# The scaling of the one-hot slot rows split off into the macro hots, and small preparation work moved to POOL

## The chip, the cores and the metric
The kernel runs on one core of a Trainium2 chip. The metric is the device time of one launch in microseconds (us). TensorE is called PE, its weight load PEld, VectorE DVE, ScalarE ACT, GpSimd POOL and SyncE SP, as in the profile.

## What is computed
One layer of a graph network with a residual and a normalisation over 50000 nodes of 64 features, 25000 edges of 64 features. `dst` is sorted, `src` is not.

```python
in_agg = jax.ops.segment_sum(edge_feat, receivers, num_segments=N_NODES)   # receivers = dst
out_agg = jax.ops.segment_sum(edge_feat, senders, num_segments=N_NODES)    # senders = src
upd_in = jnp.concatenate([in_agg, out_agg, node_feat], axis=1)
hcat = jax.nn.relu(upd_in @ W1 + b1)
x = _layernorm(x + hcat @ W2 + b2)
```

## The kernel before
The nodes are cut into 98 macros of 512 nodes and each macro into three bins; 294 bins in all. The loop at the end of the kernel takes two macros (a pair) per step, 49 steps. In each it gathers, for each of six bins, up to 128 edges by their sender and 128 by their receiver, turns them into sums by node with a matmul against a one-hot (L884), and runs the two layers (L895, L901, L914) and the normalisation on them. The gather by sender is an indirect DMA from POOL (L450) that needs, for each bin and each of its 128 slots, the row of the edge that belongs there.

Before the loop stands a preparation that finds these rows, since `src` isn't sorted. The edges lie in 196 tiles of 128 edges, one tile for each column of a [128, 196] layout.
- L497 to L508 (DVE): the macro, bin and third of each edge. The bins and macros are also written to memory and read back, broadcast over partitions, as `mates` (L342) and `room_b` (L345).
- L514 (DVE): one-hots. `code_hot` has 12 columns for each edge, `macro_hot` (in `room_a`) 98 columns for each edge, in seven parts of 28 tiles. Two tiles lie interleaved, element by element.
- L837 (PE): counts by macro and code for each tile, into five banks of PSUM; ACT copies each bank out (L748) once `counted` says so.
- L529 to L540 (DVE): seven small operations. Five are for the receivers: the cast of the sorted `dst` to `ends`, the difference `fall`, `next_below` and `row_hot` by comparison with the first node of each bin, and the reduction of `fall`. Two cast the number of each edge's row to a 16-bit pattern and then to `row_value`, the f16 value with these bits as f32 (FIRST_BITS = 1024 keeps it a normal number).
- L545 to L554 (DVE): the rank of each edge among the 32 edges of its group that share its bin.
- L560 (DVE): scans over the counts; they wait for all five copies of ACT.
- L565 (DVE): the broadcast macros are compared with the partition's number, in four parts; PE looks the counts up with them (L853), bank by bank; DVE picks one code for each edge (L571, L575) and adds up `slot` (L578).
- L587 (DVE): for each of the 196 tiles one instruction makes a [128, 384] row in f16: zero but in the column of the edge's slot, where the edge's row value stands. Fourteen such tiles are a chunk; there are four buffers for chunks, and chunk c waits for `inverted` of chunk c - 4.
- L861 (PE): three matmuls for each tile multiply these by `macro_hot` and add up in one bank, which then holds for each slot and bin the row's value. ACT copies it (L750), DVE turns the bits to row numbers (L603), and with `slots_ready` POOL starts the gathers.
- L592 to L619 (DVE) and L844 to L846, L867, L870 (PE): where each bin's edges start in the sorted order of the receivers, and whether the input fits the slots.

The order of the work is that of the instructions of each engine's block; semaphores tie the engines together. The heart of L587 is:

```python
made = nc.vector.tensor_scalar(by_slot[c % SLOT_BUFFERS][:, n, :], slot_count[:], slot[:, t:t + 1], row_value[:, t:t + 1], ALU.is_equal, ALU.mult)
```

Of the kernel before, what the change touches and what calls it, by code (L numbers as in the profile page):

```python
# [4 lines left out]
ALU = mybir.AluOpType  # L5
ACT = mybir.ActivationFunctionType
F32 = mybir.dt.float32
F16 = mybir.dt.float16
I32 = mybir.dt.int32
U16 = mybir.dt.uint16  # L10
AX_X = mybir.AxisListType.X

P = 128
# [5 lines left out]
MACROS = 98  # L19
# [5 lines left out]
ET = -(-N_EDGES // P)  # L25
E_PAD = ET * P
TP = ET // 2
# [22 lines left out]
BANKS = [(lo, min(lo + PER_BANK, ET)) for lo in range(0, ET, PER_BANK)]  # L50
HOT_TILES = 28
HOT_CHUNKS = ET // HOT_TILES
CHUNK = 14
CHUNKS = ET // CHUNK
SLOT_BUFFERS = 4
# [9 lines left out]
def gnn_kernel(nc, x, x_cols, src, src_cols, src_tiles, dst, dst_next, rows, rows_tiled, w1, b1, w2, b2, out):  # L65
# [3 lines left out]
    with ExitStack() as ctx:  # L69
        def sb(name, shape, dt=F32):  # L70
            return ctx.enter_context(nc.sbuf_tensor(name, shape, dt))
# [4 lines left out]
        def sem(name):  # L76
            return ctx.enter_context(nc.semaphore(name))
# [10 lines left out]
        slot_count = sb("slot_count", [P, SLOTS], F16)  # L88
        row_i = sb("row_i", [P, ET], I32)
        row_16 = sb("row_16", [P, ET], U16)  # L90
        row_value = sb("row_value", [P, ET])
# [23 lines left out]
        slot = sb("slot", [P, ET])  # L115
        slot_bits = sb("slot_bits", [P, BINS], F16)
        slot_row = sb("slot_row", [P, BINS], I32)


        room_a = sb("room_a", [P, TP * MACROS * 2], F16)  # L120
        macro_hot = room_a[:].rearrange("p (s h r) -> p s h r", s=TP, r=2)
        room_b = sb("room_b", [P, E_PAD], F16)
        edge_macro = room_b
        by_slot = [room_b[:, n * CHUNK * SLOTS:(n + 1) * CHUNK * SLOTS].rearrange("p (t c) -> p t c", t=CHUNK) for n in range(SLOT_BUFFERS)]
# [2 lines left out]
        ends_i = sb("ends_i", [P, 2, ET], I32)  # L127
        ends = sb("ends", [P, 2, ET])
# [97 lines left out]
        macro_hot_made = sem("macro_hot_made")  # L226
        counted = sem("counted")
        counts_kept = sem("counts_kept")
        group_chain = sem("group_chain")
        edge_hot_made = sem("edge_hot_made")  # L230
        upto_made = sem("upto_made")
# [194 lines left out]
        def _(pool):  # L426
# [12 lines left out]
            pool.wait_ge(consts, 12)  # L439
            nc.gpsimd.affine_select(out=ident[:], in_=ident[:], compare_op=ALU.not_equal, fill=1.0, base=0, pattern=[[-1, P]], channel_multiplier=1).then_inc(consts, 1)  # L440
            nc.gpsimd.iota(node_order[:], [[1, 8], [8, BIN_WIDE]], base=0, channel_multiplier=0, allow_small_or_imprecise_dtypes=True).then_inc(consts, 1)
            for b in range(2):
                nc.gpsimd.iota(base[b][:], [[MACRO, 2], [BIN_NODES, THIRDS]], base=b * PAIR, channel_multiplier=0, allow_small_or_imprecise_dtypes=True).then_inc(consts, 1)

# [40 lines left out]
        def _(dve):  # L485
# [38 lines left out]
                hots(macro_hot[:, at], by_two(macro_16[:, 1, :])[:, at], MACROS).then_inc(macro_hot_made, 1)  # L524


            dve.wait_ge(ends_in, 2 * 16)
            dve.wait_ge(consts, 12)
            nc.vector.tensor_copy(ends[:], ends_i[:]).then_inc(ends_chain, 1)  # L529
            dve.wait_ge(ends_chain, 1)  # L530
            nc.vector.tensor_tensor(fall[:], ends[:, 0, :], ends[:, 1, :], ALU.subtract).then_inc(ends_chain, 1)
            nc.vector.tensor_scalar(next_below[:], bin_first[:], ends[:, 1, ET - 1:ET], None, ALU.is_gt).then_inc(ends_chain, 1)
            dve.wait_ge(ends_chain, 3)
            nc.vector.scalar_tensor_tensor(out=row_hot[:], in0=bin_first[:], scalar=ends[:, 0, 0:1], in1=next_below[:], op0=ALU.is_gt, op1=ALU.subtract).then_inc(rows_hot, 1)
            nc.vector.tensor_reduce(worst[:, 0:1], fall[:], AX_X, ALU.max).then_inc(ends_chain, 1)


            nc.vector.tensor_copy(row_16[:], row_i[:]).then_inc(row_chain, 1)
            dve.wait_ge(row_chain, 1)
            nc.vector.tensor_copy(row_value[:], row_16[:].bitcast(F16)).then_inc(row_chain, 1)  # L540


            dve.wait_ge(mates_in, QUADS * 16)
            dve.wait_ge(rows_made, 2)
            nc.vector.tensor_tensor(same, mate_bins, by_two(bin_16[:, 1, :]).unsqueeze(2).to_broadcast([P, TP, 32, 2]), ALU.is_equal).then_inc(group_chain, 1)  # L545
# [19 lines left out]
                nc.vector.tensor_scalar(edge_macro[0:MACROS, part], edge_macro[0:MACROS, part], part_0[0:MACROS, 0:1], None, ALU.is_equal).then_inc(edge_hot_made, 1)  # L565


            for n, (lo, hi) in enumerate(BANKS):
                tiles = slice(lo // 2, hi // 2)
                dve.wait_ge(looked_up, n + 1)  # L570
                nc.vector.tensor_tensor(  # L571
                    picked[:, lo:hi, :].rearrange("p (s r) c -> p s r c", r=2), rank_banks[n][:, 0:(hi - lo) * CODES].rearrange("p (s r c) -> p s r c", r=2, c=CODES),
                    code_hot[:, tiles, :, :].rearrange("p s c r -> p s r c"), ALU.mult).then_inc(picked_made, 1)
                dve.wait_ge(picked_made, n + 1)
                nc.vector.tensor_reduce(rank_upto[:, lo // 2:hi // 2, :].rearrange("p s r -> p (s r)"), picked[:, lo:hi, :], AX_X, ALU.add).then_inc(rank_chain, 1)  # L575
# [1 line left out]
            dve.wait_ge(group_chain, 8)  # L577
            nc.vector.tensor_tensor(slot[:], rank_upto[:].rearrange("p s r -> p (s r)"), slot_base[:], ALU.add).then_inc(rank_chain, 1)  # L578
            dve.wait_ge(rank_chain, len(BANKS) + 1)
            dve.wait_ge(row_chain, 2)  # L580

            for c in range(CHUNKS):
                if c >= SLOT_BUFFERS:
                    dve.wait_ge(inverted, c - SLOT_BUFFERS + 1)
                for n in range(CHUNK):
                    t = c * CHUNK + n
                    made = nc.vector.tensor_scalar(by_slot[c % SLOT_BUFFERS][:, n, :], slot_count[:], slot[:, t:t + 1], row_value[:, t:t + 1], ALU.is_equal, ALU.mult)  # L587
                made.then_inc(by_slot_made, 1)

            dve.wait_ge(rows_picked, THIRDS)  # L590
# [6 lines left out]
                nc.vector.scalar_tensor_tensor(out=start_col[:, c:c + 1], in0=smaller_count[:, c:c + 1], scalar=start_banks[c][0:MACROS, ET:ET + 1], in1=start_banks[c][0:MACROS, ET + 1:ET + 2], op0=ALU.mult, op1=ALU.add).then_inc(start_chain, 1)  # L597
            dve.wait_ge(upto_made, THIRDS)
            dve.wait_ge(ends_chain, 4)
            nc.vector.tensor_reduce(worst[0:MACROS, 1:2], upto[:, :, ET - 1], AX_X, ALU.max).then_inc(ends_chain, 1)  # L600

            dve.wait_ge(slot_bits_made, 1)
# [4 lines left out]
            dve.wait_ge(verdict_chain, 2)  # L607
            nc.vector.tensor_scalar(window_start[:], first_edge[0:1, 0:BINS], float(E_PAD - P), 1.0, ALU.min, ALU.add).then_inc(windows_ready, 1)
            nc.vector.tensor_tensor(sizes[:], first_edge[0:1, 1:BINS + 1], first_edge[0:1, 0:BINS], ALU.subtract).then_inc(verdict_chain, 1)
            dve.wait_ge(ends_chain, 5)  # L610
            nc.vector.scalar_tensor_tensor(out=worst[:, 2:3], in0=worst[:, 1:2], scalar=float(-P), in1=worst[:, 0:1], op0=ALU.add, op1=ALU.max).then_inc(worst_ready, 1)
            dve.wait_ge(verdict_chain, 3)
            nc.vector.tensor_reduce(verdict[:, 0:1], sizes[:], AX_X, ALU.max).then_inc(verdict_chain, 1)
# [129 lines left out]
        @block.scalar  # L743
        def _(act):
            nc.scalar.preload_act_table(ACT.Sqrt)
            for n, (lo, hi) in enumerate(BANKS):
                act.wait_ge(counted, n + 1)
                nc.scalar.copy(counts[:, :, lo:hi], rank_banks[n][0:MACROS, 0:(hi - lo) * CODES].rearrange("p (t c) -> p c t", c=CODES)).then_inc(counts_kept, 1)  # L748
            act.wait_ge(inverted, CHUNKS)
            nc.scalar.copy(slot_bits[:], ps_slots).then_inc(slot_bits_made, 1)  # L750
            act.wait_ge(weights_in, 5 * 16)
# [76 lines left out]
        def _(pe):  # L828
            def tile_of(hots, t):
                return hots[:, t // 2, :, t % 2]  # L830
# [24 lines left out]

            for c in range(CHUNKS):
                pe.wait_ge(by_slot_made, c + 1)
                for n in range(CHUNK):
                    t = c * CHUNK + n
                    for j in range(THIRDS):  # L860
                        mm = nc.tensor.matmul(ps_slots[:, j * MACROS:(j + 1) * MACROS], by_slot[c % SLOT_BUFFERS][:, n, j * P:(j + 1) * P], tile_of(macro_hot, t), start=t == 0 and j == 0, stop=t == ET - 1, skip_group_check=True)  # L861
                mm.then_inc(inverted, 1)

            pe.wait_ge(start_chain, 2 * THIRDS + 1)
# [134 lines left out]
```

## Time and profile before
| | us |
|---|---|
| median of three timed runs | 587.66 (587.14 to 588.83) |
| the profiled execution, in all | 586.31 |
| its span in the trace | 584.5 |
| DVE busy in it | 460.0 |
| PE busy in it | 510.9 |

The mean granted clock of PE in the profiled execution is 0.97. Busy times are read against the span; an average over the span mixes the preparation with the loop, so the two are read apart, by the chain of waits, the timelines and the windows. The time outside the span, 1.8 us, belongs to no instruction.

### The profile page before, as it was taken

The page shows a single profiled execution, that of the slowest core. Times are in us where ns is not written, and L with a number is a line of the kernel's source. Part 1 is how long each engine was busy: PE and PEld are TensorE (multiplying, and loading weights), DVE is VectorE, ACT ScalarE, POOL GpSimd, SP SyncE. Part 2 cuts the span into 40 slices and gives each one's busy share as a digit, 9 for nine tenths or more (in the row PEclk, how much of TensorE's full clock was granted, in tenths as well). Part 3 has the DMA queues.
Part 4 walks back from the last instruction along what each step waited for, and adds up shares of the span by engine and source line. Part 5 has one row for each costly group of instructions (what it writes and reads, how often), then busy time and mean ns, then how long its engine had stood idle before and what let it go on. Part 6 is the DMA issues. An engine that isn't in the chain of part 4 may idle for free.

```text
span 584.5 us, 15141 instructions
## 1 busy us (share of the span) xinstructions
PE 510.9 (87%) x4926; PEld 295.8 (51%) x4926; DVE 460.0 (79%) x1835; ACT 305.6 (52%) x644; POOL 311.2 (53%) x314
## 2 busy tenths in 40 slices
PE   2933565539999999999999999999999999999992
PEld 2923565425554555555555555555554555545550
DVE  7999999736877778788787787877878778787773
ACT  0100000004676766767667676676666766667665
POOL 2000000277777767676676766767667666676200
PEclk9999979759999999999999999999999999999997
DMA  4980000033555555545555555555455545555411
GB/s 106 243 246 2 1 3 1 14 58 79 137 134 143 127 137 131 127 138 119 139 129 127 138 120 138 137 120 136 119 140 133 131 130 121 135 140 124 122 63 40
DMA packets 75699, 66.19 MB, mean 113 GB/s; under 512 B 50600, under 2 KB 51624, under 8 KB 75144
## 3 DMA queue, kind: packets, MB, share of 16 engines
q1 hardware_dynamic: 59200, 43.12, 28.2%
q0 software_dynamic: 9408, 9.80, 10.9%
q10 hardware_dynamic: 7056, 12.85, 6.0%
q8 instruction: 16, 0.26, 0.2%
q14 instruction: 19, 0.16, 0.1%
HBM read 52.78 MB, written 12.95 MB: 112 GB/s over the span
## 4 chain that ended last, share of the span: by engine, by line
PE 77%; DVE 19%; issue 1%; DMA 1%; ACT 1%; POOL 0%; SPq 0%; POOLq 0%; DVEq 0%
PE ps_hid L901 29%; PE ps_agg L884 16%; PE ps_hid L895 16%; PE ps_y L914 15%; DVE room_b L587 10%; DVE room_a L514 2%; DVE room_b L565 1%; DVE upto L560 1%; DVE mates L550 1%; DVE mates L547 1%; DVE mates L545 1%; DVE rank_upto L575 1%; DVE mates L633 1%; DMA rows_t<-rows_tiled_dram,slot_row 0%; DVE picked L571 0%
## 5 line engine op out<-in xcount | busy, mean ns | idle before, releaser
L450 POOL DMA_INDIRECT rows_t<-rows_tiled_dram,slot_row x294 | 306.9, 1044 | 233.8 <-DVE slot_row L603 107.8
L901 PE MATMUL ps_hid<-agg,w 64*128 64x512 f32 x784 | 176.4, 589 | 0.0
L756 ACT ACTIVATE room_c<-ps_hid,b 128x1024 f32<-128x1024 f32 x98 | 109.2, 1114 | 119.9 <-PE ps_hid L901 119.9
L775 ACT ACTIVATE y_t<-res,shift,rstd 128x64 f32<-128x64 f32 x392 | 135.4, 434 | 0.9 <-DVE shift L674 0.9
L901 PEld LDWEIGHTS ps_hid<-agg,w 64*128 64x128 f32 x784 | 75.9, 187 | 92.3 <-issue 92.3
L895 PE MATMUL ps_hid<-x_T,w 64*128 64x512 f32 x392 | 97.4, 615 | 0.0
L914 PE MATMUL ps_y<-room_c,w 128*32 128x256 f32 x1568 | 95.0, 382 | 0.2 <-ACT room_c L756 0.2
L633 DVE TENSOR_SCALAR mates<-node_order,local 128x176 f32<-128x176 f32 x300 | 70.1, 308 | 1.1 <-DVE local L629 0.3
L672 DVE RECIPROCAL rstd<-std 128x8 f32<-128x8 f32 x49 | 9.9, 203 | 76.0 <-ACT std L767 73.3
L633 DVE TENSOR_SCALAR hot<-node_order,local 128x176 f32<-128x176 f32 x288 | 67.3, 309 | 0.8
L914 PEld LDWEIGHTS ps_y<-room_c,w 128*32 128x32 f32 x1568 | 45.8, 109 | 38.6 <-issue 12.8
L884 PE MATMUL ps_agg<-mates,rows_t 128*64 128x168 f32 (+1 forms) x600 | 50.5, 319 | 12.3 <-DVE mates L633 12.3
L861 PE MATMUL ps_y<-room_a,room_b 128*128 128x98 f16 x588 | 35.6, 229 | 27.9 <-DVE room_b L587 27.9
L884 PEld LDWEIGHTS ps_agg<-mates,rows_t 128*64 128x64 f32 x600 | 42.0, 140 | 31.2 <-issue 30.8
L587 DVE TENSOR_SCALAR room_b<-slot_count,slot,row_value 128x384 f16<-128x384 f16 x196 | 56.9, 371 | 0.0
L658 DVE BATCH_NORM_STATS2 stats<-res 128x6 f32<-128x64 f32 x392 | 54.5, 212 | 1.7
L895 PEld LDWEIGHTS ps_hid<-x_T,w 64*128 64x128 f32 x392 | 33.7, 186 | 43.2 <-issue 43.2
L761 ACT COPY agg<-ps_agg 128x512 f32<-128x512 f32 x49 | 28.7, 586 | 46.4 <-PE ps_agg L884 46.4
L861 PEld LDWEIGHTS ps_y<-room_a,room_b 128*128 128x128 f16 x588 | 33.2, 110 | 30.3 <-DVE room_b L587 30.3
L884 PEld LDWEIGHTS ps_agg<-hot,rows_t 128*64 128x64 f32 x576 | 39.0, 137 | 18.4 <-issue 18.2
L884 PE MATMUL ps_agg<-hot,rows_t 128*64 128x168 f32 (+1 forms) x576 | 47.0, 312 | 0.0
L750 ACT CAST slot_bits<-ps_y 128x294 f16<-128x294 f32 x1 | 0.4, 404 | 83.3 <-PE ps_y L861 83.3
(106 smaller groups left out, 334.1 us busy)
## 6 DMA issues: line engine op xcount, KB each, us to landing
x_T<-x_cols_dram SPq DMA_DIRECT2D x49, 256.0 KB, 2.7
x_t<-x_dram SPq DMA_DIRECT2D x49, 256.0 KB
out_dram<-y_t ACTq DMA_DIRECT2D x49, 256.0 KB, 2.1
rows_t<-rows_dram SPq DMA_DIRECT2D x294, 32.5 KB
room_b<-macro_flat SPq DMA_DIRECT2D x4, 1200.5 KB
rows_t<-rows_tiled_dram,slot_row POOLq DMA_INDIRECT x294
mates<-bin_flat SPq DMA_DIRECT2D x4, 392.0 KB, 6.2
w<-w_dram SPq DMA_DIRECT2D x2, 192.0 KB, 25.5
```

The lines of the kernel that those rows point to most:

```text
L450: nc.gpsimd.indirect_dma_start(out=rows_t[m % 3][:, 0, t, :], out_offset=None, in_=rows_tiled[:, :], in_offset=bass.IndirectOffsetOnAxis(a ...
L587: made = nc.vector.tensor_scalar(by_slot[c % SLOT_BUFFERS][:, n, :], slot_count[:], slot[:, t:t + 1], row_value[:, t:t + 1], ALU.is_equal, ...
L633: made = nc.vector.tensor_scalar(hot[b][:, side, t, :], node_order[:].rearrange("p n i -> p (n i)"), local[b][:, side, t:t + 1], None, ALU ...
L658: last = nc.vector.bn_stats(stats[b][:, n, :], res[b][:, n, :])
L756: nc.scalar.activation(hid[:, c, :], ps_hid[c][:].rearrange("p a n -> p (a n)"), ACT.Relu, bias=b_1[:, c:c + 1]).then_inc(relu_done, 1)
L761: nc.scalar.copy(agg[:, 0, :], ps_agg[1][:]).then_inc(in_copied, 1)
L775: last = nc.scalar.activation(y_t[b][:, n, :], res[b][:, n, :], ACT.Identity, bias=shift[b][:, n:n + 1], scale=rstd[b][:, n:n + 1])
L861: mm = nc.tensor.matmul(ps_slots[:, j * MACROS:(j + 1) * MACROS], by_slot[c % SLOT_BUFFERS][:, n, j * P:(j + 1) * P], tile_of(macro_hot, t ...
L884: mm = nc.tensor.matmul(nodes, rows_t[i % 3][:, side, t, 0:D], moving, start=True, stop=True)
L895: nc.tensor.matmul(ps_hid[c][:, a, :], w_1[feats, 2, c * P:(c + 1) * P], x_T[b][feats, :], start=True, stop=False, skip_group_check=True)
L901: mm = nc.tensor.matmul(ps_hid[c][:, a, :], w_1[feats, part, c * P:(c + 1) * P], agg[feats, part, :], start=False, stop=part == 1, skip_gr ...
L914: mm = nc.tensor.matmul(ps_y[b][q * SLICE:(q + 1) * SLICE, f * 256:(f + 1) * 256], w_2[:, c, f * SLICE:(f + 1) * SLICE], units[:, q // 2, ...
```

## The change
L587 only compares: the row's value is no longer multiplied in. Instead it is multiplied into the macro hots, in place, behind the counts: ACT does it for the first 140 tiles, one instruction for each tile with `row_value` as its scale, nine tiles behind each of the first four copies of the counts and the rest behind the fifth; DVE does the last 56 tiles with one tensor_tensor between L565 and the look-ups. PE's matmuls of L861 read the multiplied hots and wait, chunk by chunk, for ACT's or DVE's part. The receivers' cast, difference and comparisons and the two casts of the row numbers move from DVE to POOL, ahead of POOL's `base` iotas; `row_hot` takes two operations there instead of one fused one. The reduction of `fall` stays on DVE but moves behind the start columns. Of the diff, all that does something is here:

```diff
@@ -50,6 +50,8 @@
 BANKS = [(lo, min(lo + PER_BANK, ET)) for lo in range(0, ET, PER_BANK)]
 HOT_TILES = 28
 HOT_CHUNKS = ET // HOT_TILES
+ROWS_BY_ACT = 5 * HOT_TILES
+BETWEEN = 9
 CHUNK = 14
 CHUNKS = ET // CHUNK
 SLOT_BUFFERS = 4
@@ -117,8 +119,10 @@
         slot_row = sb("slot_row", [P, BINS], I32)
         room_a = sb("room_a", [P, TP * MACROS * 2], F16)
         macro_hot = room_a[:].rearrange("p (s h r) -> p s h r", s=TP, r=2)
+        macro_row = macro_hot
         room_b = sb("room_b", [P, E_PAD], F16)
         edge_macro = room_b
         by_slot = [room_b[:, n * CHUNK * SLOTS:(n + 1) * CHUNK * SLOTS].rearrange("p (t c) -> p t c", t=CHUNK) for n in range(SLOT_BUFFERS)]
@@ -226,6 +230,8 @@
         macro_hot_made = sem("macro_hot_made")
         counted = sem("counted")
         counts_kept = sem("counts_kept")
+        rows_by_act = sem("rows_by_act")
+        macro_row_made = sem("macro_row_made")
         group_chain = sem("group_chain")
         edge_hot_made = sem("edge_hot_made")
         upto_made = sem("upto_made")
@@ -439,6 +445,22 @@
             pool.wait_ge(consts, 12)
             nc.gpsimd.affine_select(out=ident[:], in_=ident[:], compare_op=ALU.not_equal, fill=1.0, base=0, pattern=[[-1, P]], channel_multiplier=1).then_inc(consts, 1)
             nc.gpsimd.iota(node_order[:], [[1, 8], [8, BIN_WIDE]], base=0, channel_multiplier=0, allow_small_or_imprecise_dtypes=True).then_inc(consts, 1)
+            pool.wait_ge(consts, 13)
+            nc.gpsimd.tensor_copy(row_16[:], row_i[:]).then_inc(row_chain, 1)
+            pool.wait_ge(row_chain, 1)
+            nc.gpsimd.tensor_copy(row_value[:], row_16[:].bitcast(F16)).then_inc(row_chain, 1)
+            pool.wait_ge(ends_in, 2 * 16)
+            nc.gpsimd.tensor_copy(ends[:], ends_i[:]).then_inc(ends_chain, 1)
+            pool.wait_ge(ends_chain, 1)
+            nc.gpsimd.tensor_tensor(fall[:], ends[:, 0, :], ends[:, 1, :], ALU.subtract).then_inc(ends_chain, 1)
+            nc.gpsimd.tensor_scalar(next_below[:], bin_first[:], ends[:, 1, ET - 1:ET], None, ALU.is_gt).then_inc(ends_chain, 1)
+            nc.gpsimd.tensor_scalar(row_hot[:], bin_first[:], ends[:, 0, 0:1], None, ALU.is_gt).then_inc(ends_chain, 1)
+            pool.wait_ge(ends_chain, 4)
+            nc.gpsimd.tensor_tensor(row_hot[:], row_hot[:], next_below[:], ALU.subtract).then_inc(rows_hot, 1)
             for b in range(2):
                 nc.gpsimd.iota(base[b][:], [[MACRO, 2], [BIN_NODES, THIRDS]], base=b * PAIR, channel_multiplier=0, allow_small_or_imprecise_dtypes=True).then_inc(consts, 1)
@@ -524,22 +546,6 @@
                 hots(macro_hot[:, at], by_two(macro_16[:, 1, :])[:, at], MACROS).then_inc(macro_hot_made, 1)
-            dve.wait_ge(ends_in, 2 * 16)
-            dve.wait_ge(consts, 12)
-            nc.vector.tensor_copy(ends[:], ends_i[:]).then_inc(ends_chain, 1)
-            dve.wait_ge(ends_chain, 1)
-            nc.vector.tensor_tensor(fall[:], ends[:, 0, :], ends[:, 1, :], ALU.subtract).then_inc(ends_chain, 1)
-            nc.vector.tensor_scalar(next_below[:], bin_first[:], ends[:, 1, ET - 1:ET], None, ALU.is_gt).then_inc(ends_chain, 1)
-            dve.wait_ge(ends_chain, 3)
-            nc.vector.scalar_tensor_tensor(out=row_hot[:], in0=bin_first[:], scalar=ends[:, 0, 0:1], in1=next_below[:], op0=ALU.is_gt, op1=ALU.subtract).then_inc(rows_hot, 1)
-            nc.vector.tensor_reduce(worst[:, 0:1], fall[:], AX_X, ALU.max).then_inc(ends_chain, 1)
-            nc.vector.tensor_copy(row_16[:], row_i[:]).then_inc(row_chain, 1)
-            dve.wait_ge(row_chain, 1)
-            nc.vector.tensor_copy(row_value[:], row_16[:].bitcast(F16)).then_inc(row_chain, 1)
             dve.wait_ge(mates_in, QUADS * 16)
             dve.wait_ge(rows_made, 2)
             nc.vector.tensor_tensor(same, mate_bins, by_two(bin_16[:, 1, :]).unsqueeze(2).to_broadcast([P, TP, 32, 2]), ALU.is_equal).then_inc(group_chain, 1)
@@ -565,6 +571,14 @@
                 nc.vector.tensor_scalar(edge_macro[0:MACROS, part], edge_macro[0:MACROS, part], part_0[0:MACROS, 0:1], None, ALU.is_equal).then_inc(edge_hot_made, 1)
+            dve.wait_ge(row_chain, 2)
+            dve.wait_ge(counted, len(BANKS))
+            late = slice(ROWS_BY_ACT // 2, TP)
+            nc.vector.tensor_tensor(
+                macro_row[:, late], macro_hot[:, late],
+                by_two(row_16[:].bitcast(F16))[:, late].unsqueeze(2).to_broadcast([P, TP - ROWS_BY_ACT // 2, MACROS, 2]), ALU.mult).then_inc(macro_row_made, 1)
             for n, (lo, hi) in enumerate(BANKS):
                 tiles = slice(lo // 2, hi // 2)
                 dve.wait_ge(looked_up, n + 1)
@@ -577,14 +591,13 @@
             dve.wait_ge(group_chain, 8)
             nc.vector.tensor_tensor(slot[:], rank_upto[:].rearrange("p s r -> p (s r)"), slot_base[:], ALU.add).then_inc(rank_chain, 1)
             dve.wait_ge(rank_chain, len(BANKS) + 1)
-            dve.wait_ge(row_chain, 2)
             for c in range(CHUNKS):
                 if c >= SLOT_BUFFERS:
                     dve.wait_ge(inverted, c - SLOT_BUFFERS + 1)
                 for n in range(CHUNK):
                     t = c * CHUNK + n
-                    made = nc.vector.tensor_scalar(by_slot[c % SLOT_BUFFERS][:, n, :], slot_count[:], slot[:, t:t + 1], row_value[:, t:t + 1], ALU.is_equal, ALU.mult)
+                    made = nc.vector.tensor_scalar(by_slot[c % SLOT_BUFFERS][:, n, :], slot_count[:], slot[:, t:t + 1], None, ALU.is_equal)
                 made.then_inc(by_slot_made, 1)
             dve.wait_ge(rows_picked, THIRDS)
@@ -597,6 +610,7 @@
                 nc.vector.scalar_tensor_tensor(out=start_col[:, c:c + 1], in0=smaller_count[:, c:c + 1], scalar=start_banks[c][0:MACROS, ET:ET + 1], in1=start_banks[c][0:MACROS, ET + 1:ET + 2], op0=ALU.mult, op1=ALU.add).then_inc(start_chain, 1)
             dve.wait_ge(upto_made, THIRDS)
             dve.wait_ge(ends_chain, 4)
+            nc.vector.tensor_reduce(worst[:, 0:1], fall[:], AX_X, ALU.max).then_inc(ends_chain, 1)
             nc.vector.tensor_reduce(worst[0:MACROS, 1:2], upto[:, :, ET - 1], AX_X, ALU.max).then_inc(ends_chain, 1)
             dve.wait_ge(slot_bits_made, 1)
@@ -607,7 +621,7 @@
             dve.wait_ge(verdict_chain, 2)
             nc.vector.tensor_scalar(window_start[:], first_edge[0:1, 0:BINS], float(E_PAD - P), 1.0, ALU.min, ALU.add).then_inc(windows_ready, 1)
             nc.vector.tensor_tensor(sizes[:], first_edge[0:1, 1:BINS + 1], first_edge[0:1, 0:BINS], ALU.subtract).then_inc(verdict_chain, 1)
-            dve.wait_ge(ends_chain, 5)
+            dve.wait_ge(ends_chain, 6)
             nc.vector.scalar_tensor_tensor(out=worst[:, 2:3], in0=worst[:, 1:2], scalar=float(-P), in1=worst[:, 0:1], op0=ALU.add, op1=ALU.max).then_inc(worst_ready, 1)
             dve.wait_ge(verdict_chain, 3)
             nc.vector.tensor_reduce(verdict[:, 0:1], sizes[:], AX_X, ALU.max).then_inc(verdict_chain, 1)
@@ -743,9 +757,19 @@
         @block.scalar
         def _(act):
             nc.scalar.preload_act_table(ACT.Sqrt)
+            def rows_in_hots(lo, hi):
+                for t in range(lo, hi):
+                    put = nc.scalar.activation(macro_row[:, t // 2, :, t % 2], macro_hot[:, t // 2, :, t % 2], ACT.Identity, scale=row_value[:, t:t + 1])
+                    if (t + 1) % CHUNK == 0:
+                        put.then_inc(rows_by_act, 1)
             for n, (lo, hi) in enumerate(BANKS):
                 act.wait_ge(counted, n + 1)
                 nc.scalar.copy(counts[:, :, lo:hi], rank_banks[n][0:MACROS, 0:(hi - lo) * CODES].rearrange("p (t c) -> p c t", c=CODES)).then_inc(counts_kept, 1)
+                if n == 0:
+                    act.wait_ge(row_chain, 2)
+                rows_in_hots(n * BETWEEN, (n + 1) * BETWEEN if hi < ET else ROWS_BY_ACT)
             act.wait_ge(inverted, CHUNKS)
             nc.scalar.copy(slot_bits[:], ps_slots).then_inc(slot_bits_made, 1)
             act.wait_ge(weights_in, 5 * 16)
@@ -855,10 +879,14 @@
             for c in range(CHUNKS):
                 pe.wait_ge(by_slot_made, c + 1)
+                if (c + 1) * CHUNK <= ROWS_BY_ACT:
+                    pe.wait_ge(rows_by_act, c + 1)
+                else:
+                    pe.wait_ge(macro_row_made, 1)
                 for n in range(CHUNK):
                     t = c * CHUNK + n
                     for j in range(THIRDS):
-                        mm = nc.tensor.matmul(ps_slots[:, j * MACROS:(j + 1) * MACROS], by_slot[c % SLOT_BUFFERS][:, n, j * P:(j + 1) * P], tile_of(macro_hot, t), start=t == 0 and j == 0, stop=t == ET - 1, skip_group_check=True)
+                        mm = nc.tensor.matmul(ps_slots[:, j * MACROS:(j + 1) * MACROS], by_slot[c % SLOT_BUFFERS][:, n, j * P:(j + 1) * P], tile_of(macro_row, t), start=t == 0 and j == 0, stop=t == ET - 1, skip_group_check=True)
                 mm.then_inc(inverted, 1)
             pe.wait_ge(start_chain, 2 * THIRDS + 1)
```

## Rows read from the trace of the kernel before
**Rows 1.** The page's first line and its chain, shares by engine.
```profile
span 584.5 us, 15141 instructions
...
PE 77%; DVE 19%; issue 1%; DMA 1%; ACT 1%; POOL 0%; SPq 0%; POOLq 0%; DVEq 0%
```
**Rows 2.** The chain in order of time: start us, us, what.
```profile
19.73 0.29 DVE ends L529
...
21.91 3.43 DVE mates L545
...
52.08 56.89 DVE room_b L587 x196
```
**Rows 3.** DVE's timeline: start, us, line, operation, out<-in, count, idle before.
```profile
4.42 0.65 DVE L498 TENSOR_SCALAR room_c<-src_i 128x588 int32<-128x588 int32 x1
...
5.49 0.46 DVE L501 TENSOR_SCALAR room_c<-room_c 128x588 f32<-128x588 int32 x1
...
38.37 7.11 DVE L565 TENSOR_SCALAR room_b<-room_b,part 98x6272 f16<-98x6272 f16 x4
...
111.61 0.32 DVE L603 TENSOR_SCALAR slot_row<-slot_bits 128x294 int32<-128x294 uint16 x1 [0.25 <-ACT slot_bits L750]
...
123.03 2.91 DVE L633 TENSOR_SCALAR mates<-node_order,local 128x176 f32<-128x176 f32 x12
...
130.87 2.82 DVE L633 TENSOR_SCALAR hot<-node_order,local 128x176 f32<-128x176 f32 x12
```
**Rows 4.** One line each: count, duration ns min/median/max, first and last start, forms.
```profile
L508 DVE TENSOR_SCALAR third_slots<-room_c x1: 254/254/254, 7.7 to 7.7; 128x196 f32<-128x196 f32 x1
...
L565 DVE TENSOR_SCALAR room_b<-room_b,part x4: 1826/1844/1846, 38.4 to 43.6; 98x6272 f16<-98x6272 f16 x4
...
L587 DVE TENSOR_SCALAR room_b<-slot_count,slot,row_value x196: 367/372/379, 52.1 to 108.6; 128x384 f16<-128x384 f16 x196
...
L633 DVE TENSOR_SCALAR mates<-node_order,local x300: 292/303/520, 123.0 to 558.1; 128x176 f32<-128x176 f32 x150
```
**Rows 5.** ACT's timeline: the first and last copy of the counts, and two ACTIVATEs.
```profile
14.57 0.58 ACT L748 COPY room_c<-ps_hid 98x504 f32<-98x504 f32 x1 [12.49 <-PE ps_hid L837]
...
27.40 0.44 ACT L748 COPY room_c<-ps_agg 98x336 f32<-98x336 f32 x1 [1.75 <-PE ps_agg L837]
...
145.12 0.29 ACT L767 ACTIVATE std<-var_d,eps 128x8 f32<-128x8 f32 x1
...
146.96 2.76 ACT L775 ACTIVATE y_t<-res,shift,rstd 128x64 f32<-128x64 f32 x8
```
**Rows 6.** PE's timeline: the last look-up, and a slow and a fast chunk.
```profile
46.68 0.90 PE L853 MATMUL ps_agg<-upto,room_b 98*128 98x12 f16 x28
...
84.69 3.61 PE L861 MATMUL ps_y<-room_a,room_b 128*128 128x98 f16 x42 [1.14 <-DVE room_b L587]
88.74 2.10 PE L861 MATMUL ps_y<-room_a,room_b 128*128 128x98 f16 x42 [0.44 <-DVE room_b L587]
```
**Rows 7.** POOL's timeline: generators of constants, and the first gather.
```profile
2.23 0.29 POOL L430 IOTA row_i<- 128x196 int32 x1
...
3.17 0.47 POOL L436 IOTA slot_count<- 128x384 f16 x1
...
4.13 0.62 POOL L441 IOTA node_order<- 128x176 f32 x1
...
112.88 1.44 POOL L450 DMA_INDIRECT rows_t<-rows_tiled_dram,slot_row  x1 [107.75 <-DVE slot_row L603]
```
**Rows 8.** Windows: start:end, length, busy PE PEld DVE ACT POOL, clock, DMA, GB/s.
```profile
84.00:88.00 4.00, 3.31 (x41) 3.32 (x42) 4.00 (x15) 0.00 (x0) 0.00 (x0) 0.50 0.02 4
...
126.00:584.00 458.00, 447.86 (x3920) 236.47 (x3920) 346.89 (x1555) 301.17 (x637) 296.55 (x285) 0.99 0.50 123
```
**Rows 9.** Line L342, the mates' four transfers: issues, and time to landing.
```profile
L342 SPq DMA_DIRECT2D mates<-bin_flat x4: 332/422/424, 9.9 to 11.2; - x4
...
DMA to landing us min/median/max: 4.0/6.2/8.5
```

## The prediction, made blind
> **What bounds the kernel now.** I read the page first: shares of busy time and the chain that ended last. PE carries 77% of the chain and DVE 19%, and the DVE part names lines of the preparation [rows 1]. Then the chain in order of time and the windows, which split the run in two. Up to the slots at 111.6 us the chain runs almost wholly on DVE [rows 2, 3]; from 126 us on it is PE's, the loop over 49 pairs of macros, in which this change touches nothing. So what is asked is by how much the end of the preparation moves; the loop is carried along with it, at PE busy 447.9 of 458 us and a granted clock of 0.99 before and, I assume, after [rows 8].
>
> Within the preparation the chain gives the blocks: the hots by macro up to 19.7 us, small operations up to 21.9, the rank among mates, the scans, the compares of L565 from 38.4 us, the look-ups, then L587 alone: 196 instructions from 52.08 us, 56.89 us long, half of the preparation [rows 2, 3]. In L587 DVE waits for nobody, and PE needs only 2.1 us of each chunk of 14 (14 x 0.290 = 4.06 us) where its clock is full [rows 6].
>
> **L587 loses its second operation and with it one per-partition operand.** This is the main term. The interval now is 56.89/196 = 0.290 us, for a duration of 0.372 [rows 2, 4]. What does one operand less bring? L565 and L633 are compares with one such operand, at 6272 f16 elements in 1.844 us and 176 f32 elements in 0.303 us [rows 4]. If an f32 element takes twice an f16 one, these give 1.541 us for 5920 f16 elements, 0.260 ns each, and 0.211 us of fixed cost. L508, without an operand of this kind, takes 0.254 for 196 f32 elements, so 0.152 fixed; L587 has 0.372 - 0.100 = 0.272 fixed [rows 4]. The three steps are even: 0.06 us for each operand. The new duration is then 0.311. For the interval there are three routes. L587's less 0.061: 0.229. L633's twelve in a row take 2.82 us where they are least disturbed, (2.82 - 0.303)/11 = 0.229, plus 0.008 for the longer row: 0.237; the first twelve, 2.91 us, give 0.245 [rows 3]. L565's (7.11 - 1.844)/3 = 1.755, less 1.633 of elements, plus 0.100: 0.222 [rows 3]. I take 0.234, between the first and the second, which have the nearest shapes; the ends are 0.222 and 0.245. Term: 196 x (0.234 - 0.290) = **-11.0 us** (-13.4 to -8.9).
>
> **DVE multiplies the last 56 tiles.** One new tensor_tensor of 28 x 98 x 2 = 5488 f16 elements with a broadcast second input, between L565 and the look-ups. L545 has this form at 6272 elements and takes 3.43 us [rows 2]: 3.43 x 5488/6272 = **+3.0 us**. It stands full on DVE's path. Behind it are queued the ten instructions of the look-up; PE, which feeds them, finished its last bank at 47.6 [rows 6], so it now has them all ready and nothing is added. Its own waits are met: PE's last count was there when ACT copied it at 27.4 us [rows 5].
>
> **Seven DVE operations leave their place**, six of them for POOL, where they are seven, and one (the reduction of the falls) for the end of L587. From L529's start to L545's start is 21.91 - 19.73 = 2.18 us [rows 2], so **-2.2 us**. What is next late behind them: the mates' broadcast, four transfers issued from 9.9 to 11.2 us that took 4.0 to 8.5 us to land [rows 9]. The latest fits 11.2 + 8.5 = 19.7 us, just when DVE now asks for it, so at most tenths are lost. The scan of L560, now run from 33.4, the end of L545's block, would start at 31.2 and needs ACT's fifth copy of counts, see below. The macros' broadcast is what L565 reads. No row says when it landed, only that L565 never waited, its last part being read from 43.6 us [rows 4]. Asked for 0.9 us earlier (2.2 less POOL's 1.3, below), it costs 0 to 0.9; I take 0, since all four parts were found in place. The reduction of the falls moves to just ahead of L603, which waited 0.25 us for ACT [rows 3]; L508 took 0.25 us for as many elements [rows 4], so 0 to 0.1 us, and I take 0.05.
>
> **What POOL's work costs DVE.** POOL gets two casts of 196, one of 392, a subtraction of 196, two compares of 294 and a subtraction of 294, in front of its waits for the slots; it waited 107.75 us for the slots [rows 7], and PE wants the result only behind the counts. ACT wants the row values behind its first copy, at 15.2 [rows 5]. So their own length is covered twice over; all of POOL's DMAs are queued far behind. POOL's nearest rows are generators of 196 and 384 elements at 0.29 and 0.47 us [rows 7], 294 lying between at 0.38; by these the seven take 3 x 0.29 + 0.47 + 3 x 0.38 = 2.5 us, and about 3.2 if the two with two inputs take double. But do they hold up DVE, which is the path here? L498 took 0.65 us beside POOL's L441 of 0.62 us; L501, as many elements without it, 0.46 [rows 3, 7]. That is 0.19 us lost beside 0.62, a third, to a POOL operation that only writes. A third of 2.5 is 0.8; all of it is 2.5 to 3.2; nothing is possible too. I take **+1.3 us**, half of 2.5, since the new operations read as well as write.
>
> The Trainium skill speaks against this part: "SBUF — State Buffer", section "Who interferes with whom", says that a DVE instruction with two SBUF inputs is shut out by a GpSimd instruction that reads SBUF, and one in a two-port mode by any, each for the other's whole length. By that rule the term would be the full POOL time; by the rows at L498 a part of it. It is the first rival below, at 3.2.
>
> **ACT puts rows into 140 tiles**, in place, each an ACTIVATE on 98 f16 elements with a scale per partition. Nearest row: L775, 64 elements with two such operands, eight in 2.76 us, (2.76 - 0.434)/7 = 0.332 apart [rows 5]. ACT's rate from L748, (0.58 - 0.44)/168 = 0.83 ns an element [rows 5], adds 34 x 0.83 = 0.028: 0.36 us. If the absent bias costs nothing, L767 (0.29 for 8 elements, one operand) against L775 says about 0.1 less: 0.27 to 0.36; unoverlapped 0.46 is the upper bound. At 0.36 the copies and 9 rows between them end the fifth copy at 15.15 + 4 x (9 x 0.36 + 0.5) + 0.1 = 30.2 us, before the scan's 31.2 + 1.3. The rest, 104 x 0.36, ends at 67.6. PE needs the tenth chunk's rows at about 87. Nothing on the path: **0**; at 0.46 the fifth copy comes at 33.8, 1.3 us late.
>
> **PE's added waits.** Before each of the 14 chunks PE now also waits for ACT's 14 rows or DVE's product; behind that wait are queued that chunk's 42 matmuls. All are long made, so 0. PE's chunk takes 2.1 us at the full clock and 3.61 where the granted clock is 0.5 (the chunk at 84.7, for instance) [rows 6, 8]. DVE's chunk now takes 3.28 us: PE at half clock is slower than DVE by 0.3 us a chunk, but four buffers absorb that, and only what runs at the end counts. The last chunk at full clock costs 2.1 us, at half clock 1.5 us more. I take full.
>
> **Sum.** -11.0 + 3.0 - 2.2 + 1.3 + 0.05 = **-8.8 us**. Against the profiled execution, 584.5 span and 586.31 in all, that gives 575.7 and 577.5. The median of the three timed runs is 587.66, 1.35 above the profiled one; the same step from it gives **578.9 us**, which I forecast.
>
> **Rivals.**
> 1. POOL and DVE shut each other out fully: term 3.2 instead of 1.3, net -6.9, 580.8 us. For it: L498 beside POOL; against: the loss there was a third of POOL's time. 15%.
> 2. PE at half clock becomes the bound of the whole stage: first chunk ready after 3.3 us, then 14 x 3.61 = 50.5, against 45.9 + 2.1: +5.8, net -3.0, 584.7 us. For it: the stretch at 0.50 [rows 8]. Against it: most chunks took 2.1 us as the one at 88.7 does [rows 6]. 5%.
> 3. ACT's rows take 0.46 us and hold up the fifth copy of counts, so the scan: +0 to +1.3, 579.5 us. 4%.
> 4. Slower than before: L587's interval does not follow the operand. If each compare still starts 0.290 us after the last, because a short f16 instruction is bound by issue and drain and not by its operands, the main term is 0 and the rest stands: +3.0 - 2.2 + 1.3 + 0.05 = +2.2, 589.9 us. It decides from an interval of 0.279 upwards (2.2/196 = 0.011 gained). Against it: L633, equally short, already runs at 0.229. 6%. That the change fails to shorten L587 at all is this same case.
>
> My forecast's own case has the remaining 70%.
>
> **Range and chances.** Best corner: -13.4 + 3.0 - 2.2 + 0 = -12.6, 575.1. Worst without rivals 2 and 4: -8.9 + 3.0 - 2.2 + 3.2 + 0.1 + 1.5 (last chunk at half clock) = -3.3, 584.4. I give 575.0 to 584.5, which keeps rivals 1 and 3 and leaves out 2 and 4. A measurement of this kernel can tell about 0.3%, 1.8 us, from no change. Faster: my case and rivals 1 to 3, 0.94 less 0.01 for rival 2 ending within 0.3%: 0.93. Slower: rival 4, of which 0.01 ends within 0.3%: 0.05. Same: 0.02.
>
> **What would show it.** In the profile after: L587's successor at 0.31 us and 0.23 apart, 46 us in all; one product of about 3.0 us behind L565; the hots by macro still ending at 19.7 us, or stretched where POOL's seven operations lie; ACT's rows 0.27 to 0.36 apart and done by 70 us; the first indirect gather at about 104.1 instead of 112.9 [rows 7]; the loop unchanged at 458 us. The prediction is wrong if the compares are over 0.25 apart, if PE waits for ACT's or DVE's rows, or if the loop itself changes.

## The result and the profile after
The changed kernel takes 577.9 us (median, 577.37 to 578.37), the one before 587.4 us beside it; the ratio is 0.9834, 95% interval 0.9814 to 0.9854. That is faster by 1.7%, 9.5 us between the medians. The forecast was 578.9, in a range of 575.0 to 584.5. The profiled execution has a span of 575.3 us in 577.37, against 584.5 in 586.31: 9.2 us less by the span.

The page's first line and the chain, shares by engine, answer to [rows 1]:
```profile
span 575.3 us, 15296 instructions
...
PE 78%; DVE 18%; issue 1%; DMA 1%; ACT 1%; POOL 0%; SPq 0%; POOLq 0%; DVEq 0%
```
The chain in order of time (start us, us, what) answers to [rows 2]:
```profile
10.63 11.09 DVE room_a L536 x7
21.72 3.35 DVE mates L551
...
45.25 2.92 DVE room_a L577
...
54.77 45.02 DVE room_b L600 x196
...
102.44 0.31 DVE slot_row L617
```
The block of compares, L600 now, shrank from 56.89 to 45.02 us. The product L577 is new at 2.92 us. The mates' block starts at 21.72 us where it started at 21.91: of the 2.18 us that the small operations had taken, only 0.19 shows as gained (0.24 by the scans behind them, which start at 33.31 and 33.07).

One line each, as in [rows 4]: the compares, and the rows put in by ACT:
```profile
L600 DVE TENSOR_SCALAR room_b<-slot_count,slot x196: 300/302/320, 54.8 to 99.5; 128x384 f16<-128x384 f16 x196
...
L763 ACT ACTIVATE room_a<-room_a,row_value x140: 390/396/412, 17.0 to 57.8; 128x98 f16<-128x98 f16 x140
```
DVE's timeline ahead of the hots and ahead of the slots, as in [rows 3]:
```profile
4.13 0.72 DVE L519 TENSOR_SCALAR room_c<-src_i 128x588 int32<-128x588 int32 x1 [0.88 <-DMA src_i<-src_tiles_dram]
...
5.82 0.76 DVE L523 TENSOR_SCALAR room_c<-room_c 128x588 f32<-128x588 int32 x1
6.61 1.04 DVE L525 SCALAR_TENSOR_TENSOR room_c<-room_c 128x588 f32<-128x588 int32 x1
7.69 0.96 DVE L528 SCALAR_TENSOR_TENSOR bin<-macro,room_c 128x588 f16<-128x588 f16 x1
...
102.01 0.35 DVE L613 TENSOR_REDUCE worst<-fall 128x1 f32<-128x196 f32 x1
102.27 0.16 DVE L614 TENSOR_REDUCE worst<-upto 98x1 f32<-98x12 f16 x1
102.42 0.32 DVE L617 TENSOR_SCALAR slot_row<-slot_bits 128x294 int32<-128x294 uint16 x1
```
L523 is the old L501: 0.76 us where it took 0.46 [rows 3]. The reduction that was moved fills the 0.25 us in which L603 waited for ACT [rows 3]; L617 follows it without idle time. ACT's and POOL's timelines:
```profile
29.94 0.42 ACT L769 COPY room_c<-ps_agg 98x336 f32<-98x336 f32 x1
30.26 27.91 ACT L763 ACTIVATE room_a<-room_a,row_value 128x98 f16<-128x98 f16 x104
```
```profile
4.49 0.56 POOL L450 CAST row<-row_i 128x196 uint16<-128x196 int32 x1
5.11 0.46 POOL L452 CAST row_value<-row 128x196 f32<-128x196 f16 x1
5.52 0.74 POOL L456 CAST ends<-ends_i 128x392 f32<-128x392 int32 x1
6.35 0.68 POOL L458 TENSOR_TENSOR fall<-ends 128x196 f32<-128x196 f32 x1
7.02 1.54 POOL L459 TENSOR_SCALAR next_below<-bin_first,ends 128x294 f32<-128x294 f32 x1
8.55 1.06 POOL L460 TENSOR_SCALAR row_hot<-bin_first,ends 128x294 f32<-128x294 f32 x1
9.70 1.59 POOL L462 TENSOR_TENSOR row_hot<-row_hot,next_below 128x294 f32<-128x294 f32 x1
...
103.72 1.49 POOL L472 DMA_INDIRECT rows_t<-rows_tiled_dram,slot_row  x1 [92.20 <-DVE slot_row L617]
```
ACT is done with its 140 tiles at 58.2 us, 29 us before PE starts the tenth chunk, at 87.0. The first gather starts at 103.72 us where it started at 112.88 [rows 7], 9.16 us earlier. From there to the span's end it is 471.6 us in both (575.3 - 103.7 and 584.5 - 112.9): the loop only moved.

### The profile page after: what moved, and what is told of

Read it like the earlier page. It is cut to its first block, busy times and chain, and to the rows that moved or that the text cites. A ratio compares the mean times of both kernels' runs of the same rounds, so it can differ in the third digit from the quotient of the medians.

```text
span 575.3 us, 15296 instructions
## 1 busy us (share of the span) xinstructions
PE 506.1 (88%) x4926; PEld 291.6 (51%) x4926; DVE 450.5 (78%) x1830; ACT 342.8 (60%) x784; POOL 314.8 (55%) x321
## 4 chain that ended last, share of the span: by engine, by line
PE 78%; DVE 18%; issue 1%; DMA 1%; ACT 1%; POOL 0%; SPq 0%; POOLq 0%; DVEq 0%
PE ps_hid L929 29%; PE ps_agg L912 16%; PE ps_hid L923 16%; PE ps_y L942 16%; DVE room_b L600 8%; DVE room_a L536 2%; DVE room_b L571 1%; DVE upto L566 1%; DVE mates L556 1%; DVE mates L553 1%; DVE mates L551 1%; DVE rank_upto L589 1%; DVE mates L647 1%; DVE room_a L577 1%; DMA rows_t<-rows_tiled_dram,slot_row 0%
## 5 line engine op out<-in xcount | busy, mean ns | idle before, releaser
L889 PE MATMUL ps_y<-room_a,room_b 128*128 128x98 f16 x588 | 30.7, 213 | 23.1 <-DVE room_b L600 23.1
L600 DVE TENSOR_SCALAR room_b<-slot_count,slot 128x384 f16<-128x384 f16 x196 | 45.0, 304 | 0.0
L889 PEld LDWEIGHTS ps_y<-room_a,room_b 128*128 128x128 f16 x588 | 28.8, 100 | 25.0 <-DVE room_b L600 25.0
L763 ACT ACTIVATE room_a<-room_a,row_value 128x98 f16<-128x98 f16 x140 | 38.1, 397 | 0.0
```

Of the source, the lines that this page charges most:

```text
L763: put = nc.scalar.activation(macro_row[:, t // 2, :, t % 2], macro_hot[:, t // 2, :, t % 2], ACT.Identity, scale=row_value[:, t:t + 1])
```

## The experiments
The kernels were run together with the kernel before. Each one's time is its median; the changed kernel is at 577.9.

**e1: two per-partition operands again.** `one_col` is a column of ones.
```diff
-slot_count[:], slot[:, t:t + 1], None, ALU.is_equal)
+slot_count[:], slot[:, t:t + 1], one_col[:], ALU.is_equal, ALU.mult)
```


> The kernel after the change, but the compare multiplies again, by a column of ones read per partition, so it has two per-partition operands and two operations as before; the result is unchanged. Theory (an operand costs 0.06 us an instruction): duration back to 0.372 us, interval from 0.230 to 0.290, the 196 instructions from 45.0 to 56.9 us, the run 11.9 us over the changed kernel, about 589.8. This is also the price of the blind text's rival 4, slower than before by 2.4 us. Rival (the gain came from elsewhere, such as PE's fuller clock): the run stays near 578.

Measured: 589.21 us (588.78 to 589.81), 1.0043 of the kernel before, interval 1.0028 to 1.0058, so slower than before. The compares took 56.9 us again, 0.372 each. With them stand two rows of DVE's timeline, to which e4 to e6 are compared:
```profile
L600 DVE TENSOR_SCALAR room_b<-slot_count,slot,one_col x196: 362/372/380, 54.5 to 111.0; 128x384 f16<-128x384 f16 x196
...
21.37 3.41 DVE L551 TENSOR_TENSOR mates<-mates,bin 128x6272 f16<-128x6272 f16 x1
...
32.77 5.15 DVE L566 TENSOR_TENSOR_SCAN upto<-room_c 98x784 f16<-98x784 f32 x3
```
That is 11.3 us over the changed kernel by the medians and 11.5 by the spans (586.8 and 575.3), against 11.9 expected; its other work ended 0.3 us earlier, since the mates started at 21.37. The gain and more than the gain lies in this one line. Everything else that the change does, taken together, costs 2.1 us as long as this line isn't made cheaper.

**e2: two operations, one per-partition operand.**
```diff
-slot_count[:], slot[:, t:t + 1], None, ALU.is_equal)
+slot_count[:], slot[:, t:t + 1], 1.0, ALU.is_equal, ALU.mult)
```


> As e1_two_operands, but the second operation multiplies by the constant 1.0 held in the instruction: two operations, one per-partition operand. Theory (the operand is what costs, the operation nothing): interval 0.230 us, the run equal to the changed kernel, about 577.9. Rival (the second operation costs, not the operand): interval 0.290 us and about 589.8 as in e1_two_operands. A split in between, such as 0.26 us, would give 583.8 and make both true in part.

Measured: 577.8 us (576.76 to 578.46).
```profile
L600 DVE TENSOR_SCALAR room_b<-slot_count,slot x196: 306/310/323, 54.5 to 99.2; 128x384 f16<-128x384 f16 x196
```
The 196 instructions start from 54.5 to 99.2 us, 44.7/195 = 0.229 apart, as in the changed kernel. A single one is some 8 ns longer, which its neighbours hide. So the second operation is free here and the second operand read per partition costs the whole 0.060 us.

**e3: all rows by ACT.** The product on DVE is taken out.
```diff
-ROWS_BY_ACT = 5 * HOT_TILES
+ROWS_BY_ACT = ET
...
-            nc.vector.tensor_tensor(
-                macro_row[:, late], macro_hot[:, late],
...
-                if (c + 1) * CHUNK <= ROWS_BY_ACT:
-                    pe.wait_ge(rows_by_act, c + 1)
-                else:
-                    pe.wait_ge(macro_row_made, 1)
+                pe.wait_ge(rows_by_act, c + 1)
```


> ACT puts the rows into all 196 tiles and DVE's product (2.92 us on the chain) is gone. Theory (the product lies in full on DVE's path and ACT has room): ACT done at 30.3 + 160 x 0.268 = 73.2 us, the last chunk wanted at about 96, so 2.9 us less, about 575.0. Rival (ACT becomes the bound, PE waits for its rows, or the copies of counts are late): the run stays at 578 or above, with PE's idle time before the last chunks put down to ACT.

Measured: 575.2 us (573.95 to 575.36), 0.9802 of before, interval 0.9787 to 0.9817. That is 2.7 us under the changed kernel, for the 2.9 forecast. ACT's timeline:
```profile
29.14 42.86 ACT L755 ACTIVATE room_a<-room_a,row_value 128x98 f16<-128x98 f16 x160
98.78 0.40 ACT L766 CAST slot_bits<-ps_y 128x294 f16<-128x294 f32 x1 [26.78 <-PE ps_y L878]
```
ACT is done at 72.0 us and then idles for 26.8. None of PE's waits names it. The product lay in full on the path.

**e4: the small work on DVE, none on POOL.**
```diff
-            nc.gpsimd.tensor_copy(row_16[:], row_i[:]).then_inc(row_chain, 1)
...
+            nc.vector.tensor_copy(row_16[:], row_i[:]).then_inc(row_chain, 1)
...
             dve.wait_ge(src_in, 3 * 16)
...
+            nc.vector.tensor_copy(ends[:], ends_i[:]).then_inc(ends_chain, 1)
...
+            nc.vector.tensor_tensor(fall[:], ends[:, 0, :], ends[:, 1, :], ALU.subtract).then_inc(ends_chain, 1)
...
```


> POOL gets none of the new work. The four operations for the receivers stand on DVE again behind the hots, 1.53 us from L529 to L535 in the profile of before; the two casts of row numbers stand on DVE ahead of its wait for the sources, where it idles 0.9 us. Theory (POOL's work held up DVE by 1.8 us): from the arrival of the sources to the last hot 14.4 us again instead of 16.6 less what the later landing made, hots done at 19.7 to 19.9 us, net -1.8 + 1.5 = -0.3, about 577.6. Rival (the stretch of DVE was not POOL's): hots still done at 21.6 us, and the run 1.5 us over the changed kernel, 579.4.

Measured: 577.38 us (576.66 to 577.52), 0.9834 of before. The two theories lie 1.8 us apart. The median excludes the second, which stood at 579.4, but can't tell the first one's 0.3 us from nothing. The timeline of DVE can:
```profile
9.06 10.56 DVE L526 TENSOR_TENSOR room_a<-count,macro 128x2744 f16<-128x2744 f16 x7
19.55 0.35 DVE L541 CAST ends<-ends_i 128x392 f32<-128x392 int32 x1
...
21.06 3.42 DVE L551 TENSOR_TENSOR mates<-mates,bin 128x6272 f16<-128x6272 f16 x1
```
Without POOL's work the hots are done and the next operation starts at 19.55 us. In e1, e2 and e3, which leave POOL's work as the change has it and in which the sources came as early, the next operation starts at 21.37. So POOL's seven operations cost DVE 1.8 us. The four operations that DVE takes back cost it 1.5. Against this order of the work, moving it to POOL was worth nothing: the mates start at 21.06 us here and at 21.37 there.

**e5: POOL's work for the receivers twice.** The second time goes into a buffer that the loop needs only later; nobody reads the result.
```diff
+            pool.wait_ge(rows_hot, 1)
+            nc.gpsimd.tensor_copy(ends_2, ends_i[:]).then_inc(second_chain, 1)
+            pool.wait_ge(second_chain, 1)
+            nc.gpsimd.tensor_tensor(fall_2, ends_2[:, 0, :], ends_2[:, 1, :], ALU.subtract).then_inc(second_chain, 1)
...
```


> The changed kernel, with POOL's five operations for the receivers done once more behind the first time, into memory that nobody reads. The seven operations of the changed kernel cost DVE 1.8 us by e4_small_work_on_dve. Theory (each POOL operation that meets DVE's hots holds it up for about its own pass over the data): 1.2 to 1.4 us more, hots done near 22.8 us instead of 21.4, the run about 579.2. Rival (only the short operations before the hots were held up, the hots with their long instructions are not): hots done at 21.5 us and the run at 577.9.

Measured: 579.73 us (579.02 to 579.91), 1.8 over the changed kernel.
```profile
9.84 12.35 DVE L550 TENSOR_TENSOR room_a<-count,macro 128x2744 f16<-128x2744 f16 x7
22.12 3.41 DVE L565 TENSOR_TENSOR mates<-mates,bin 128x6272 f16<-128x6272 f16 x1
25.56 3.53 DVE L567 TENSOR_TENSOR mates<-mates,behind 128x6272 f16<-128x6272 f16 x1
29.13 4.68 DVE L570 TENSOR_TENSOR mates<-mates 128x3136 f16<-128x3136 f16 x5
...
34.13 5.15 DVE L580 TENSOR_TENSOR_SCAN upto<-room_c 98x784 f16<-98x784 f32 x3
```
```profile
21.26 5.08 POOL L474 TENSOR_SCALAR hot<-bin_first,hot 128x294 f32<-128x294 f32 x1
26.42 3.35 POOL L476 TENSOR_TENSOR hot<-hot 128x294 f32<-128x294 f32 x1
```
The hots took 12.35 us, for 11.40 in e1 and 10.56 in e4, so they are held up too. That they would be done only at 22.8 was wrong: POOL was slower than expected, its last two operations fell into the mates' block, and took their toll there. At the scan, 34.13 us against 32.77 in e1 with sources 0.1 us earlier, the five have cost 1.5 us, 0.29 each. The 1.8 us of the medians is no measure of this: in the profiled executions the first gather starts only 1.07 us later than in the changed kernel (104.79 and 103.72), with sources 0.33 us earlier, and the loop behind it took 473.2 us for 471.6. Over the nine kernels' traces the loop took 471.4 to 473.2 us, and no run says why. So a step of 1 or 2 us is read from the preparation's timeline here and not from the whole time.

**e6: POOL's work behind the hots.**
```diff
+            pool.wait_ge(macro_hot_made, HOT_CHUNKS)
             pool.wait_ge(ends_in, 2 * 16)
```


> POOL's five operations for the receivers wait until the last hot by macro is made, so they meet DVE's products of 3.4 us over the mates. Theory (the two engines take turns, instruction by instruction, whatever DVE's is): hots done near 20.0 us, but the mates' block longer by what the hots gain, and POOL's operations stretched to about 3.4 us apart, so that PE's start matmuls come after 33 us; the run within 1 us of 577.9. Rival (products of this form do not meet POOL, or far less): 1.2 to 1.5 us gained, 576.5, with POOL's operations at their own 0.5 to 0.8 us.

Measured: 577.32 us (576.60 to 577.66). The timelines of DVE and of POOL:
```profile
19.81 3.42 DVE L552 TENSOR_TENSOR mates<-mates,bin 128x6272 f16<-128x6272 f16 x1
23.27 3.61 DVE L554 TENSOR_TENSOR mates<-mates,behind 128x6272 f16<-128x6272 f16 x1
26.91 5.33 DVE L557 TENSOR_TENSOR mates<-mates 128x3136 f16<-128x3136 f16 x5
```
```profile
19.95 3.65 POOL L457 CAST ends<-ends_i 128x392 f32<-128x392 int32 x1 [14.17 <-DVE room_a L537]
23.69 3.65 POOL L459 TENSOR_TENSOR fall<-ends 128x196 f32<-128x196 f32 x1
27.32 2.56 POOL L460 TENSOR_SCALAR next_below<-bin_first,ends 128x294 f32<-128x294 f32 x1
29.88 1.18 POOL L461 TENSOR_SCALAR row_hot<-bin_first,ends 128x294 f32<-128x294 f32 x1
31.15 0.90 POOL L463 TENSOR_TENSOR row_hot<-row_hot,next_below 128x294 f32<-128x294 f32 x1
```
POOL's cast starts at 19.95 us and ends at 23.60, just behind the end of DVE's product at 23.23; its subtraction, from 23.69, ends at 27.34 behind the next one at 26.88. POOL's operation lasts for the length of a DVE instruction, and DVE pays in the next one: L554 took 3.61 us for 3.43 in e1, and the five of L557 took 5.33 for 4.19, while the gaps between DVE's instructions did not grow. From the start of the first product to the scan it is 12.75 us here and 11.40 in e1 (32.77 - 21.37): 1.35 us for five operations, 0.27 each. So the toll is paid wherever the work meets DVE, and the first theory held in the main. It had two details wrong: only the first two operations were stretched that far, and PE's start matmuls began at 32.1 us, not after 33. The toll of 0.27 is also a mean of unequal parts: instruction by instruction, what DVE loses here is between 0 and 0.50 us. The two casts, which POOL does here ahead of the hots, cost 0.2 us together: from DVE's first source operation to its first product it is 15.92 us here (3.89 to 19.81) and 15.72 in e7 (4.19 to 19.91), where POOL has none of this work. That the run is 0.6 us lower lies within what can be told.

**e7: what the experiments point to.** All rows by ACT; nothing new on POOL; the casts of row numbers ahead of the sources; ACT casts the receivers; the difference and its reduction behind the window starts.
```diff
...
+            act.wait_ge(ends_in, 2 * 16)
+            nc.scalar.copy(ends[:], ends_i[:]).then_inc(ends_chain, 1)
...
```


> What the experiments point to: ACT puts the rows into all 196 tiles; POOL gets no new work; the two casts of row numbers stand in DVE's idle time ahead of the sources; ACT casts the receivers in its idle time; two operations of the receivers, 0.85 us, stand on DVE behind the hots; the difference and its reduction stand on DVE behind the window starts, where it waits 8.4 us for the gathers. Theory: -2.9 (product) -1.8 (POOL) +0.85 against the changed kernel, 3.8 us less: about 574.1. Rival (the gains do not add up, a landing of the mates or of the macros becomes late): 575.2 as in e3_all_rows_by_act or more, with DVE waiting on a DMA ahead of the mates or of L565's compares.

Measured: 574.16 us (573.47 to 575.72), 0.9786 of before, interval 0.9765 to 0.9807. That is 3.7 us under the changed kernel, for 3.8 expected. DVE's timeline:
```profile
3.16 0.59 DVE L503 CAST row<-row_i 128x196 uint16<-128x196 int32 x1
3.78 0.26 DVE L505 CAST row_value<-row 128x196 f32<-128x196 f16 x1
4.19 0.77 DVE L509 TENSOR_SCALAR room_c<-src_i 128x588 int32<-128x588 int32 x1
...
20.75 3.42 DVE L548 TENSOR_TENSOR mates<-mates,bin 128x6272 f16<-128x6272 f16 x1
...
98.67 0.31 DVE L603 TENSOR_SCALAR slot_row<-slot_bits 128x294 int32<-128x294 uint16 x1 [0.40 <-ACT slot_bits L767]
```
Neither the mates nor the macros were late, though asked for 1.2 us earlier than before. Against e3 it gains 1.0 us by the medians and 0.2 by the spans (571.9 and 571.7), a step at the edge of what whole times tell. The preparation shows it: the first gather starts at 99.94 us for 100.52 in e3, though the first sources were used 0.3 us later; together 0.9, where -1.8 + 0.85 had been worked out. The step from the changed kernel is clear.

## Why the prediction was right, and where it was off
The net was forecast at -8.8 us and is -9.2 by the spans. That it is so near is in part luck: the compares gave 0.9 us more than forecast, and POOL's work took 0.5 us more. Point by point:
- **The compares**: -11.0 forecast, -11.87 measured (56.89 - 45.02). The interval is 0.230 us. The first of the three routes, one operand's step off the old interval, gave 0.229; taking 0.234, to lean on L633, was the error. e2 shows that the operand, not the operation, is what costs, as the working had it from the three fixed costs, and e1 shows that no other part of the change brings a gain of this size.
- **The product**: +3.0 forecast, 2.92 measured; e3 shows that it stood wholly on the path.
- **Seven operations off DVE**: -2.2 as read, and nothing behind them came late. e4 and e7 confirm that mates and macros are there in time.
- **POOL's work**: this is the term that was mis-sized, +1.3 forecast and 1.8 measured (21.37 in e1 to e3 less 19.55 in e4). Two things in it were wrong. The seven operations were priced by generators at 2.5 us in all; even the two casts took 0.56 and 0.46 where 0.29 was assumed. And the share was guessed. What the runs show is a toll that is much alike on average: 1.8/7 = 0.26, 1.5/5 = 0.29 and 1.35/5 = 0.27 us for each operation, though DVE's instructions beside them are of 0.5 to 3.4 us. The move to POOL thus gave back 1.8 of its 2.2 us.
- **Rival 1**: its price of 3.2 us did not come, but its mechanism isn't refuted. The rule of the Trainium skill behind it ("SBUF — State Buffer", "Who interferes with whom") agrees with the trace on POOL's side: two of its operations in e6, 3.65 us each, end 0.37 and 0.46 us behind DVE's products. On DVE's side the loss was 0.27 us for each of POOL's operations, in the instruction behind the product. If the two engines shut each other out, this loss is the time that POOL really works, and the rival was priced too high; if they share, it is a part of that time. No run has these operations without DVE beside them, so which of the two it is stays open.
- **ACT**: 0 on the path, as forecast. Its instructions came 27.91/104 = 0.268 us apart, at the lower end of 0.27 to 0.36, and ended at 58.2 us instead of 67.6. This is where the working put it for an absent bias that costs nothing. No run has a bias to compare with, but rival 3, at 0.46, did not come.
- **PE**: no wait for rows. Rival 2 did not come; the last chunk ran at the full clock in all kernels shown.
- **The moved reduction**: 0, the wait of 0.25 us covered it.
- **Sources**: the profiled execution got them at 4.13 us instead of 3.94, which cost 0.19 that has nothing to do with the change (e1 to e3 have them by 4.01).

The sum with the measured terms: -11.87 + 2.92 - 2.18 + 1.82 + 0.19 = -9.1, for -9.16 at the first gather. Rival 4's price was near though it did not come: e1 is the kernel whose interval doesn't fall, and it is slower than before by 2.1 us by the medians and 2.4 at the first gather (115.29 and 112.88), where +2.2 had been worked out.

## What to carry to other kernels
In a loop of many short DVE instructions, count the operands that are read per partition, before the arithmetic: one less was worth 0.06 us each here, and a scale can often be put into the other factor of the matmul, by an engine that idles. Small work that is moved to POOL isn't free for DVE while DVE is the path: compare its toll, 0.27 us for each operation on average here, with what it takes on DVE, and look first for DVE's own idle stretches and for ACT. When work is split between an idle engine and the one on the path, size the idle engine's part by the time at which it is needed; here ACT could take all of it.

## What had not been expected of the hardware
- A second arithmetic operation with a constant in the instruction costs nothing in the interval of a [128, 384] f16 compare: 0.229 us from start to start with it (e2) and without it (the changed kernel). A second per-partition operand costs 0.060 (e1), although it is a single value for each partition.
- A POOL operation that meets DVE's long product lasts until that product ends (3.65 us for a cast that took 0.74 in the changed kernel), while DVE's own product isn't stretched (3.42 us); the next one is, to 3.61 us.
- The granted clock of PE in the stage of L861 fell to half for two chunks at a time in the kernel before [rows 8] and in e1, where PE works 2.1 us in each 4.06; from 64 us on it stayed full in the changed kernel, where PE works 2.1 us in each 3.2. The windows of the changed kernel and of e1 (start:end, length, busy PE, PEld, DVE, ACT, POOL, clock, DMA share, GB/s):
```profile
64.00:80.00 16.00, 10.45 (x210) 9.69 (x210) 16.00 (x72) 0.00 (x0) 0.00 (x0) 1.00 0.00 1
80.00:102.00 22.00, 14.61 (x294) 13.56 (x294) 21.93 (x94) 0.02 (x1) 0.00 (x0) 1.00 0.01 3
```
```profile
83.00:86.00 3.00, 2.99 (x37) 3.00 (x38) 3.00 (x11) 0.00 (x0) 0.00 (x0) 0.50 0.00 0
87.00:99.00 12.00, 6.26 (x126) 5.82 (x126) 12.00 (x43) 0.00 (x0) 0.00 (x0) 1.00 0.01 2
```
It cost nothing in either, as DVE was the bound and the slow chunks still fit. Why the clock held in the denser run was not tried.
